# Negating the mean and adding epsilon on GpSimd instead of VectorE in a layer-norm and mixture-of-experts kernel

**Profile.** One profiled execution on the slowest core, in us unless ns is written; L12 is line 12 of the kernel. 1 busy time (PEld: TensorE's weight loads), 2 busy tenths in 40 slices (PEclk: granted clock), 3 DMA queues, 4 the chain that ended last, 5 costly groups with the idle time before them and its releaser, 6 DMA issues.

```text
span 192.7 us, 4030 instructions
## 1 busy us (share of the span) xinstructions
PE 166.7 (87%) x1388; PEld 118.4 (61%) x1388; DVE 144.8 (75%) x450; ACT 114.0 (59%) x259; POOL 95.3 (49%) x105
## 2 busy tenths in 40 slices
PE   0698699999998899998989996797885999899794
PEld 0464475664654675597867872143444997899793
DVE  3599999999999499879999985698695644142173
ACT  3188779999988953550789979440432453533200
POOL 5474749519423000493999892000678773673300
PEclk9999789999999999999999999999999999999999
DMA  5969840000000000000322351400126378516765
GB/s 130 361 199 263 256 126 0 0 0 0 2 3 0 0 0 0 3 3 0 112 109 111 125 201 69 152 0 0 31 54 196 107 157 232 149 19 207 230 254 186
DMA packets 15076, 19.51 MB, mean 101 GB/s; under 512 B 2512, under 2 KB 9936, under 8 KB 15056
## 3 DMA queue, kind: packets, MB, share of 16 engines
q1 hardware_dynamic: 13968, 17.94, 28.7%
q0 software_dynamic: 1088, 1.31, 3.7%
HBM read 12.69 MB, written 6.55 MB: 100 GB/s over the span
## 4 chain that ended last, share of the span: by engine, by line
PE 34%; DVE 26%; issue 14%; POOL 9%; DMA 8%; ACT 5%; SPq 1%; POOLq 0%; DVEq 0%; ACTq 0%
DVE conv L1200 10%; PE bank L1097 9%; POOL gate_z L501 5%; DMA gate_z<-norm_rows,slot_row 4%; PE bank L994 4%; DVE st L1174 3%; DMA xs<-in_x 3%; POOL rstd L412 3%; PE bank L1116 3%; PE bank L883 2%; ACT xn L544 2%; PE bank L980 2%; PE bank L911 2%; PE bank L1081 2%; PE bank L966 2%
## 5 line engine op out<-in xcount | busy, mean ns | idle before, releaser
L412 POOL TENSOR_TENSOR rstd<-var,minus_half 128x8 f32<-128x8 f32 (+1 forms) x16 | 21.7, 1356 | 28.8 <-DVE var L1182 23.4
L1200 DVE SCALAR_TENSOR_TENSOR conv<-u,vec,conv 128x127 f32<-128x127 f32 (+5 forms) x48 | 34.9, 772 | 0.6
L501 POOL DMA_INDIRECT gate_z<-norm_rows,slot_row x16 | 16.6, 1035 | 22.1 <-DVE slot_row L1408 17.6
L768 PE MATMUL bank<-win_t,ident 128*128 128x128 f32 (+1 forms) x86 | 25.7, 434 | 0.0
L768 PEld LDWEIGHTS bank<-win_t,ident 128*128 128x128 f32 x86 | 13.5, 201 | 8.5 <-issue 8.2
L1097 PE MATMUL bank<-gate_z,conv 128*128 128x128 bf16 x288 | 16.6, 219 | 1.3 <-issue 1.2
L1116 PE MATMUL bank<-gate_z,experts 128*128 128x128 f32 x128 | 16.2, 278 | 1.3 <-issue 1.3
L1097 PEld LDWEIGHTS bank<-gate_z,conv 128*128 128x128 bf16 x288 | 16.1, 98 | 1.8 <-issue 1.8
L994 PE MATMUL bank<-wout_g,y 128*128 128x128 f32 x128 | 16.3, 281 | 0.7 <-DVE y L1330 0.7
L883 PE MATMUL bank<-xn_t,win_t 128*128 128x512 f32 x32 | 16.4, 613 | 0.5 <-ACT xn_t L569 0.4
L544 ACT ACTIVATE xhat<-hs,neg_shift,rstd 128x128 f32<-128x128 f32 x28 | 11.5, 483 | 8.6 <-POOL neg_shift L414 8.6
(11 more groups left out here) (214 smaller groups left out, 360.8 us busy)
## 6 DMA issues: line engine op xcount, KB each, us to landing
experts<-in_w SPq DMA_DIRECT2D x48, 128.0 KB, 3.0
norm_rows<-xhat SPq DMA_DIRECT2D x8, 256.0 KB, 2.1
sum_rows<-hs SPq DMA_DIRECT2D x8, 256.0 KB, 2.2
hs<-sum_rows SPq DMA_DIRECT2D x8, 256.0 KB, 5.8
out<-hs SPq DMA_DIRECT2D x7, 256.0 KB, 2.3
xs<-in_x SPq DMA_DIRECT2D x3, 512.0 KB, 7.0
xs<-in_x SPq DMA_DIRECT2D x2, 256.0 KB, 3.5
y<-in_w_mod SPq DMA_DIRECT2D x1, 384.0 KB, 4.5
```

Of the source, the lines that this page charges most:

```text
L412: ins = pool.tensor_tensor(r, var[:, kind, b, j0:j0 + n], minus_half[:, 0:n], ALU.pow)
L501: pool.indirect_dma_start(out=picked[:, t // B, t % B, :], out_offset=None, in_=norm_rows, in_offset=bass.IndirectOffsetOnAxis(ap=slot_row ...
L768: pe.matmul(dest[:, 0:n], ident[:, :], win_t[:, 0:n], start=True, stop=True)
L1200: ins = dve.scalar_tensor_tensor(out=out, in0=seen, scalar=tap, in1=out, op0=ALU.mult, op1=ALU.add)
```

**Timings so far.**

| what | value |
|---|---|
| time, median of 3 runs | 194.87 us (193.51 to 196.54) |
| profiled execution | 194.5 us, span 192.7 us, clock 0.991 |
| TensorE matmul busy | 166.7 us (87%) |
| VectorE busy | 144.8 us (75%) |
| ScalarE busy | 114.0 us (59%) |
| GpSimd busy | 95.3 us (49%) |
| GpSimd busy, 96 to 118 us | 18.90 of 22 us |

**Computes.**

```python
mod = (_silu(L0_c) @ L0_wmod).reshape(4, 6, 1, -1)
h = _layernorm(x) * (1 + ca) + sa              # x: 4 x 1024 x 128
x = x + ga * _L0_attn_ref(h, ...)              # own layer norm, projection, conv, gated scan, projection
h = _layernorm(x) * (1 + cb) + sb
x = x + gb * _L0_ffn_ref(h, ...)               # router, top 32 tokens per expert, 16 experts, scatter-add
# every _layernorm: (x - mean) / sqrt(var + 1e-5)
```

**Patch.** VectorE's `bn_aggr` writes mean and variance side by side into one tile, `moments`, and raises the semaphore itself; its two small operations are gone. GpSimd's `power` negates the mean, adds epsilon, and then does its two operations as before. The three places that normalise with an unmultiplied mean subtract it. VectorE waits on its own semaphore before it overwrites the statistics that were aggregated.

```diff
-        mean_var = sb("mean_var", [P, STEPS, 2])
-        neg_mean = sb("neg_mean", [P, 3, B, STEPS])
+        moments = sb("moments", [P, 3, B, STEPS, 2])
         neg_shift = sb("neg_shift", [P, 3, B, STEPS])
-        var = sb("var", [P, 3, B, STEPS])
         rstd = sb("rstd", [P, 3, B, STEPS])
...
                 r = rstd[:, kind, b, j0:j0 + n]
-                ins = pool.tensor_tensor(r, var[:, kind, b, j0:j0 + n], minus_half[:, 0:n], ALU.pow)
-                order.after(ins)
-                pool.tensor_tensor(neg_shift[:, kind, b, j0:j0 + n], neg_mean[:, kind, b, j0:j0 + n], r,
-                                   ALU.mult).then_inc(rstd_ready, 1)
+                mean, var = moments[:, kind, b, j0:j0 + n, 0], moments[:, kind, b, j0:j0 + n, 1]
+                shift = neg_shift[:, kind, b, j0:j0 + n]
+                pool.tensor_scalar(shift, mean, -1.0, None, ALU.mult)
+                order.after(pool.tensor_scalar(r, var, LN_EPS, None, ALU.add))
+                order.after(pool.tensor_tensor(r, r, minus_half[:, 0:n], ALU.pow))
+                pool.tensor_tensor(shift, shift, r, ALU.mult).then_inc(rstd_ready, 1)
...
             def tile_moments(kind, src, stats, b):
 
+                if aggregated[0] > 0:
+                    dve.wait_ge(var_ready, aggregated[0])
...
             def mean_variance(kind, stats, b):
                 for j in range(STEPS):
-                    ins = dve.bn_aggr(mean_var[:, j, :], stats[:, j, :])
-                order.after(ins)
-                dve.tensor_scalar(neg_mean[:, kind, b, :], mean_var[:, :, 0], -1.0, None, ALU.mult)
-                dve.tensor_scalar(var[:, kind, b, :], mean_var[:, :, 1], LN_EPS, None, ALU.add
-                                  ).then_inc(var_ready, 1)
+                    ins = dve.bn_aggr(moments[:, kind, b, j, :], stats[:, j, :])
+                ins.then_inc(var_ready, 1)
+                aggregated[0] += 1
...
+                    if k1 >= 1:
+                        dve.wait_ge(moments_ready, k1)
                     for j in range(HALF):
                         ins = dve.bn_stats(st1[:, hf * HALF + j, :], hs[:, b, hf * HALF + j, :])
                     order.after(ins)
                     for j in range(HALF):
-                        ins = dve.bn_aggr(mean_var[:, hf * HALF + j, :], st1[:, hf * HALF + j, :])
-                    order.after(ins)
-                    dve.tensor_scalar(neg_mean[:, 2, b, tiles], mean_var[:, tiles, 0], -1.0, None, ALU.mult)
-                    dve.tensor_scalar(var[:, 2, b, tiles], mean_var[:, tiles, 1], LN_EPS, None, ALU.add
-                                      ).then_inc(moments_ready, 1)
+                        ins = dve.bn_aggr(moments[:, 2, b, hf * HALF + j, :], st1[:, hf * HALF + j, :])
+                    ins.then_inc(moments_ready, 1)
```

More of the change, by code:

```diff
@@ L437, in late_norm @@
                 for j in range(HALF, STEPS):
-                    ins = pool.tensor_scalar(xhat[:, j, :], xs[:, b, j, :], neg_mean[:, 0, b, j:j + 1],
-                                             rstd[:, 0, b, j:j + 1], ALU.add, ALU.mult)
+                    ins = pool.tensor_scalar(xhat[:, j, :], xs[:, b, j, :], moments[:, 0, b, j, 0:1],
+                                             rstd[:, 0, b, j:j + 1], ALU.subtract, ALU.mult)
                 ins.then_inc(xhat_late_ready, 1)
@@ L1158, in _ @@
             dve.memset(ones[:, :], 1.0).then_inc(ones_ready, 1)
+            aggregated = [0]
             def tile_moments(kind, src, stats, b):
+                if aggregated[0] > 0:
+                    dve.wait_ge(var_ready, aggregated[0])
                 tiles = list(range(STEPS))
@@ L1218, in _ @@
             for j in range(HALF, STEPS):
-                ins = dve.tensor_scalar(xhat[:, j, :], xs[:, 0, j, :], neg_mean[:, 0, 0, j:j + 1],
-                                        rstd[:, 0, 0, j:j + 1], ALU.add, ALU.mult)
+                ins = dve.tensor_scalar(xhat[:, j, :], xs[:, 0, j, :], moments[:, 0, 0, j, 0:1],
+                                        rstd[:, 0, 0, j:j + 1], ALU.subtract, ALU.mult)
             order.after(ins)
@@ L1359, in _ @@
                 ins = dve.tensor_scalar(xhat3[:, 1, j, :], hs[:, B - 1, HALF + j, :],
-                                        neg_mean[:, 2, B - 1, HALF + j:HALF + j + 1],
-                                        rstd[:, 2, B - 1, HALF + j:HALF + j + 1], ALU.add, ALU.mult)
+                                        moments[:, 2, B - 1, HALF + j, 0:1],
+                                        rstd[:, 2, B - 1, HALF + j:HALF + j + 1], ALU.subtract, ALU.mult)
             ins.then_inc(last_norm_ready, 1)
```

**Effect.** The kernel now needs 3.4% more time.

The changed kernel takes 201.0 us (median of 4 runs, 200.44 to 201.68), the kernel before 195.2 us in the same comparison; the ratio is 1.0337, 95% interval 1.0285 to 1.0389. It is slower, and outside the predicted range. The profiled execution took 201.68 us, its span is 199.9 us (192.7 before).

What follows compares the result with a forecast made beforehand. The prediction took GpSimd to set the third norm's pace, with VectorE's saving there idle time. It summed 0.85 - 0.5 + 0.6 + 0.15 to about 1.1 us slower: 196.0 us, range 194.0 to 198.0.

Steps and rivals of the forecast that it cites:

- the third norm's term: Third norm: GpSimd's period grows about 0.25 us, five periods, 0.7 us shows after absorption; last power adds 0.15; 0.85 us.
- The last unit's handover: End of the third norm: the last power was to add 0.15 us.
- the 0.6 us set: Second norm's last handover, beside VectorE's convolution: two more GpSimd operations there cost net 0.6 us.
- The saving of 0.5 us on VectorE's own chain: Second norm: handovers of batches 1 and 2 lie on VectorE's chain and save 0.5 us together.
- the two terms of the second norm: Second norm: 0.5 us saved at the handovers of batches 1 and 2, 0.6 us lost at the last one.
- The rival: Third norm: TensorE alone paces, GpSimd's lag is absorbed, freed VectorE feeds it sooner; 193.4 us, no chance of its own given.
- the first handover: The first handover from VectorE to GpSimd was to cost 0.15 us.

Runs made afterwards that it cites:

- means and variances side by side: The changed kernel with a batch's means stored together and its variances together, so GpSimd reads without gaps; 201.14 us, ratio 1.034.
- the convolution held: The changed kernel, with VectorE starting the convolution after the last batch's second-norm aggregation only once GpSimd's power is done; 197.34 us in a single execution.

**Why the prediction was wrong.**

The forecast was about 1 us slower, 196.0 us, and within 2%. Measured were 201.0 us against 195.2.

**Main cause: GpSimd set the pace of the third norm, and the change put two more operations into each of its periods.** In the changed kernel GpSimd's period there is 4.59 us against 4.05 us, and the stretch from VectorE's first gating to its last residual addition takes 34.40 us against 31.71. With that norm alone put back on VectorE the period is 4.05 us and the stretch 31.71 us again, and the kernel takes 197.74 us, ratio 1.0151 instead of 1.0337. The kernel before with two spare operations on GpSimd in this place, and nothing moved, has the 4.59 us, a stretch of 34.68 us, and takes 200.36 us; of the 6.5 us between its profiled span and that of the kernel before 3.0 us lie in this stretch and 1.8 us behind it, where the granted clock fell.

**The failed step was the size of the third norm's term, set at 0.85 us.** The prediction saw the mechanism: GpSimd paces the third norm, VectorE's saved time was idle time, part of the lag is absorbed by TensorE. It put 0.4 us between the semaphore and the power, from a small product of 0.20 us whose successor started 0.16 us later. With that it got 0.25 us per period, five periods, and 0.7 us at the end. Measured: two operations of 0.24 and 0.23 us, start to start 0.30 and 0.31 us, so that the power starts 0.70 us after the base operation's end. The period grows by 0.54 us. Five periods make 2.7 us, the first unit's power another 0.36 us (7.08 us after the first gating before, 7.44 after), and 0.4 us is absorbed: the last base operation had ended 0.52 us ahead of the residual addition, and now ends 0.11 us ahead of it. That makes about 2.65 us, and the stretch grew by 34.40 - 31.71 = 2.69 us. The last unit's handover adds about 0.4 us (20.74 to 21.18 us from the last residual addition to the gather indices) where 0.15 us had been set. The term was 0.85 us and measured 3.1 us.

The 0.16 us had been read from a row whose end overlaps the next row's start; the constant operations start only 0.06 us after the one before has ended. The Trainium skill, in Perfetto Trace Analysis under the GPSIMD Engine Instruction, advises timing GpSimd by the spacing from start to start. The trace agrees that it is the spacing, 0.30 us, and not the 0.24 us row, that adds up to the longer period; the spacing must be that of the same pair of operations.

**The last handover of the second norm costs more than the 0.6 us set.** It runs beside VectorE's convolution. There GpSimd's epsilon took 0.99 us, its power 1.86 and its product 0.83, against 0.24, 1.67 and 0.20 us at an earlier handover, where VectorE took statistics and no convolution ran. From the start of that convolution to the first gating it took 27.80 us (58.00 to 85.80) against 26.39 before (56.50 to 82.89): 1.4 us more, or 1.1 us counted from the end of the aggregation, behind which VectorE no longer does its two small operations. With VectorE made to wait until GpSimd was done the four rows took 0.25, 0.25, 1.67 and 0.20 us, and the stretch from the first convolution to the first gating 54.18 us instead of 55.66 (53.93 before), in one execution. With the third norm alone put back this stretch took 55.69 us, and with two spare operations in the third norm and nothing moved 54.03 us: it goes with the first two norms. (With these put back it took 55.83 us, but there TensorE's granted clock fell to 0.68 for 5 us, which cost 1.7 us.) The Trainium skill, in SBUF — State Buffer under "SBUF: two separate sides", says that a VectorE operation with two SBUF inputs and a GpSimd operation that reads SBUF take a shared port pair in turn, each for a whole instruction. The convolution operations have two such inputs, and the rows agree for two of the small operations, epsilon and product; the negation ahead of them took 0.25 us as elsewhere, and the power beside the convolution was only 0.19 us longer.

**The saving of 0.5 us on VectorE's own chain did not come.** The two removed operations per batch did shorten VectorE's work, but from the first convolution to the one beside the last handover it took 27.86 us against 27.54: behind the handover ahead of it GpSimd's own normalisation of late tiles started 4.24 us after the end of VectorE's aggregation instead of 3.10, that normalisation took 6.24 us instead of 4.56, and VectorE waited 0.70 us for it at 54.43 us. Why it took longer no run here tells apart. Together the two terms of the second norm had been set at +0.1 us, and that stretch grew by 1.73 us.

**The rival, that TensorE alone paces the third norm and absorbs GpSimd's lag so that the kernel gets faster, did not happen.** VectorE, freed of its stalls behind GpSimd, waited for GpSimd's base operation instead, 2.08 us before the last unit.

**What stays open.** The three stretches above explain 4.86 us of the 7.2 us between the profiled spans, and 1.73 + 2.69 + 0.44 is also most of the 5.8 us between the medians. The rest lies in the first 30 us and in the expert stage, which differ by 1.1 to 1.6 us between kernels with equal code there; so whether the first handover cost the 0.15 us set for it is open too. With the first two norms put back on VectorE and the third left changed the kernel still took 201.03 us (ratio 1.0267, interval 1.019 to 1.0343), so the share of the first two norms rests on the traces, and on the 197.74 us of the kernel that moves these two alone, more than on that time. The losses of the two halves, 1.5% and 2.7%, add up to more than the 3.4% of the whole; in the profiled execution with the first two norms put back, TensorE's granted clock fell in two stretches where it was 1.00 in the changed kernel, and that cost about 1.7 and 1.3 us. When it fell in the other executions no trace shows.

**What to carry to other kernels.**

Before moving small operations to an engine, read its period in the stage where it paces the work, not its busy share of the whole span: GpSimd was busy 49% overall and lacked only 0.17 us per 4.05 us unit where the operations went. Price a small operation by the spacing of equal operations on that engine, and multiply it by the number of periods in which nothing absorbs it. An operation that waits 0.8 us behind another engine is not a cost if the work it feeds waits for that same engine.

**What the runs showed of the hardware that was not expected.**

A GpSimd operation with a constant on 128x4 elements takes 0.23 to 0.24 us, with or without a gap between elements, and the next starts 0.30 us after its start; on VectorE the same took 0.16 us, with the next starting 0.07 us after its start.

TensorE's granted clock differs between executions where the work is the same. From 124 to 127 us it was 1.00 in the changed kernel, 0.64 in the mean with the first two norms put back and 0.50, the lower of the two levels, with the two spare operations, each after the same wait of TensorE of 1.73 us for ScalarE. With means and variances side by side and with the convolution held the wait was 1.72 us, and the clock stayed at 1.00. Where the third norm kept its period of 4.05 us (the kernel before, and the third norm put back) the wait was 1.19 to 1.20 us and the clock 1.00. In the first three the way from the last residual addition to the gather indices took 21.18, 22.46 and 22.54 us. What decided it no run here tells apart.
